# Four attention layers on eight cores: two-pass scores in the third layer, a new order in the local layer, and split column terms in the second

### What is the reference?

```python
# x: (2, 32, 32, 768) float32; 12 heads of 64, 1024 tokens per image
x = x + local_attention(gn(x))          # layer 0: 7x7 window, 4 key/value heads, no bias
x = x + attention(gn(x), rel_h, rel_w)  # layer 1: full, relative position terms
x = x + attention(gn(x))                # layer 2: full, no position terms
x = x + attention(gn(x), rel_h, rel_w)  # layer 3: full, relative position terms
# gn: group norm over 32 groups of 24 channels and all tokens, no scale or shift
# attention with position terms:
#   q, k, v = x @ w_qkv + b
#   logits[(h,w),(i,j)] = q.k / 8 + q.Rh[h,i] + q.Rw[w,j]
#   out = softmax(logits) @ v, then @ w_proj + b_proj
```

### What does the change do?

In the layer without position terms (the third) the upper and lower 64 rows both get the queries, the keys' high part stands in the upper rows and their low part in the lower; two products replace three. The fourth layer gets its one-hot rows back. In the local layer GpSimd makes the rounded queries instead of ScalarE, VectorE takes each maximum before the rest of its step, and from group 10 on the values alternate between two banks. In the second layer the column term of one row becomes two products of six heads each, written to different partitions, and ScalarE reads one of them.

```diff
+BARE = (False, False, True, False)
+OUT_BANKS0 = 10
+        def value_bank(kind, i):
+            return pjb if kind == 0 and i >= OUT_BANKS0 and i % 2 else pvb
...
@@ sync
+                        if BARE[u.layer - 1]:
+                            sp.dma_start(probs[D:P, 0, :], onehot_in).then_inc(S["onehot_in"], 16)
...
@@ tensor, rel_row
-                    pe.matmul(scb[D + SIDE:P, r % 4, 0:HEADS * SIDE], rel_all[:, 1, r, :],
-                              heads[0:D, :, r:TOK:SIDE], start=True, stop=True).then_inc(S["rel_ps"], 1)
+                    half = HEADS // 2
+                    pe.matmul(scb[D + SIDE:P, r % 4, 0:half * SIDE], rel_all[:, 1, r, :],
+                              heads[0:D, 0:half, r:TOK:SIDE], start=True, stop=True)
+                    pe.matmul(scb[SIDE:D, r % 4, 0:half * SIDE], rel_all[:, 1, r, :],
+                              heads[0:D, half:HEADS, r:TOK:SIDE], start=True, stop=True).then_inc(S["rel_ps"], 1)
@@ tensor, score
+                        if BARE[u.layer]:
+                            pe.matmul(psum, q_high, ma[:, kv % 3, keys], start=True, stop=False)
+                            mm = pe.matmul(psum, q_low, ma[:, kv % 3, keys], start=False, stop=True)
+                            continue
                         pe.matmul(psum, q_high, ma[:, kv % 3, keys], start=True, stop=False)
                         pe.matmul(psum, q_low, ma[:, kv % 3, keys], start=False, stop=False)
                         mm = pe.matmul(psum, q_high, ml[:, kv % 3, keys], start=False, stop=True)
@@ tensor, values
+                    bank = value_bank(kind, i)
                     if g % OUT_TILES[kind] == 0:
-                        pe.wait_ge(S["o_dve"], u.at("o_dve", g // OUT_TILES[kind]))
+                        two = kind == 0 and i > OUT_BANKS0
+                        pe.wait_ge(S["o_dve"], u.at("o_dve", i - 1 if two else i))
...
@@ scalar
+                    if BARE[u.layer]:
+                        act.activation(x[D:P, n, 0, cols], bank, ACT.Identity, bias=bq8[0:D, n:n + 1], scale=SCALE)
...
                         act.activation(heads[D:D + SIDE, :, r * SIDE:(r + 1) * SIDE],
                                        scb[D:D + SIDE, r % 4, 0:HEADS * SIDE].rearrange("k (n w) -> k n w", w=SIDE),
+                                       ACT.Copy, scale=1.0 / SCALE)
+                        act.activation(heads[D + SIDE:P, half:HEADS, r:TOK:SIDE],
+                                       scb[SIDE:D, r % 4, 0:half * SIDE].rearrange("k (n h) -> k n h", h=SIDE),
                                        ACT.Copy, scale=1.0 / SCALE).then_inc(S["relh_done"], 1)
...
-                for k in range(3):
+                for k in range(3 if kind else 0):
                     set_high(k)
...
-                    if u.set_at(s) is not None:
+                    if kind and u.set_at(s) is not None:
                         set_high(u.set_at(s))
@@ vector
+                    low_part = ma[D:P, head % 3, cols] if BARE[u.layer] else ml[0:D, head % 3, cols]
...
+                    dve.wait_ge(S["onehot_in"], u.at("onehot_in", 16))
+                    for i in range(3):
+                        dve.tensor_copy(ma[D:P, i, :], probs[D:P, 0, :]).then_inc(S["onehot_back"], 1)
...
-                        dve.tensor_scalar(heads[D + SIDE:P, :, r:TOK:SIDE],
+                        dve.tensor_scalar(heads[D + SIDE:P, 0:half, r:TOK:SIDE],
...
+                    if kind == 0 and s < u.tiles:
+                        reduce(s)
                     if 1 <= s <= u.tiles:
                         invert(s - 1)
                     if u.out_of(s - 1) is not None:
                         out_add(u.out_of(s - 1))
                     fill(s)
-                    if s < u.tiles:
+                    if kind and s < u.tiles:
                         reduce(s)
@@ gpsimd
-                if kind == 1 and not REL[u.layer]:
...
-                    pool.memset(heads[D:P], 0.0).then_inc(S["rel_zero"], 1)
...
+                def set_high(k):
+                    if k >= 3:
+                        pool.wait_ge(S["score_ps"], u.at("score_ps", (k - 2) * PARTS[kind]))
+                    wide = PARTS[kind] * P
+                    part = k * PARTS[kind] % HT[kind] * P
+                    pool.tensor_copy(sa[:, k % 3, 0:wide],
+                                     heads[:, head_at(kind, k * PARTS[kind] // HT[kind]), part:part + wide]) \
+                        .then_inc(S["s_high"], 1)
...
                     if u.set_at(s) is not None:
+                        if kind == 0:
+                            set_high(u.set_at(s))
                         set_low(u.set_at(s))
```

More of the change, by code:

```diff
@@ L132 @@
     "rel_ps": (0, SIDE, 0, OWN_ROWS), "relh_done": (0, SIDE, 0, OWN_ROWS), "relw_done": (0, SIDE, 0, OWN_ROWS),
-    "rel_zero": (0, 0, 1, 0),
+    "onehot_in": (0, 0, 0, 16), "onehot_back": (0, 0, 0, 3),
     "s_high": by_kind(*SETS), "s_low": by_kind(*SETS),
@@ L614, in score @@
                         pe.wait_ge(S["s_low"], u.at("s_low", part + 1))
+                    if g == 0 and RAISED["onehot_back"][u.layer]:
+                        pe.wait_ge(S["onehot_back"], u.at("onehot_back", 3))
                     if t == 0:
@@ L650, in values @@
                     pe.wait_ge(S["low_done"], u.at("low_done", (g + 2) * BANKS[kind]))
+                    i = g // OUT_TILES[kind]
+                    bank = value_bank(kind, i)
                     if g % OUT_TILES[kind] == 0:
-                        pe.wait_ge(S["o_dve"], u.at("o_dve", g // OUT_TILES[kind]))
+                        two = kind == 0 and i > OUT_BANKS0
+                        pe.wait_ge(S["o_dve"], u.at("o_dve", i - 1 if two else i))
+                        if kind == 0 and i == OUT_BANKS0 + 1:
+                            pe.wait_ge(S["k_low"], u.at("k_low", 4 * KV[kind]))
                     if t == 0 and kv % 2 == 0:
@@ L667, in values @@
                                 src = flat[:, base + both[0] * width + at:base + both[0] * width + at + P]
-                            mm = pe.matmul(pvb[:, 0, col + both[0] * P:col + (both[-1] + 1) * P],
+                            mm = pe.matmul(bank[:, 0, col + both[0] * P:col + (both[-1] + 1) * P],
                                            vop[:, kv // 2 % 2, kt, kv % 2].rearrange("p a d -> p (a d)"), src,
@@ L850, in unit @@
                         act.wait_ge(S["relw_done"], u.at("relw_done", SIDE))
-                    elif kind:
-                        act.wait_ge(S["rel_zero"], u.at("rel_zero", 1))
-                    else:
+                    elif kind == 0:
                         act.wait_ge(S["mask_in"], u.at("mask_in", 16))
@@ L873, in out_read @@
                     act.wait_ge(S["value_ps"], u.at("value_ps", (i + 1) * OUT_TILES[kind] // 2))
-                    act.activation(x[e * D:(e + 1) * D, n, 0, at:at + wide], pvb[0:D, 0, 0:wide],
+                    act.activation(x[e * D:(e + 1) * D, n, 0, at:at + wide], value_bank(kind, i)[0:D, 0, 0:wide],
                                    ACT.Copy).then_inc(S["o_act"], 1)
@@ L1104, in q_read @@
                     dve.wait_ge(S["q_ps"], u.at("q_ps", i + 1))
+                    if BARE[u.layer]:
+                        dve.tensor_scalar(x[D:P, n, 1, cols], bank, SCALE, bq8[D:P, n:n + 1], ALU.mult, ALU.add)
                     dve.tensor_scalar(x[0:D, n, 1, cols], bank, SCALE, bq8[D:P, n:n + 1],
@@ L1111, in k_read @@
                     dve.wait_ge(S["k_high"], u.at("k_high", 4 * n + 2 * h + e + 1))
-                    dve.scalar_tensor_tensor(ml[0:D, head % 3, cols], bank[e * D:(e + 1) * D, :],
+                    low_part = ma[D:P, head % 3, cols] if BARE[u.layer] else ml[0:D, head % 3, cols]
+                    dve.scalar_tensor_tensor(low_part, bank[e * D:(e + 1) * D, :],
                                              par[e * D:(e + 1) * D, u.layer % 2, 1, n:n + 1],
@@ L1146, in unit @@
                         dve.wait_ge(S["rel_ps"], u.at("rel_ps", r + 1))
-                        dve.tensor_scalar(heads[D + SIDE:P, :, r:TOK:SIDE],
-                                          scb[D + SIDE:P, r % 4, 0:HEADS * SIDE].rearrange("k (n h) -> k n h", h=SIDE),
+                        half = HEADS // 2
+                        dve.tensor_scalar(heads[D + SIDE:P, 0:half, r:TOK:SIDE],
+                                          scb[D + SIDE:P, r % 4, 0:half * SIDE].rearrange("k (n h) -> k n h", h=SIDE),
                                           1.0 / SCALE, None, ALU.mult).then_inc(S["relw_done"], 1)
@@ L1197, in out_add @@
                     dve.wait_ge(S["o_act"], u.at("o_act", i + 1))
-                    dve.tensor_tensor(o, pvb[D:P, 0, 0:wide], o, ALU.add).then_inc(S["o_dve"], 1)
+                    dve.tensor_tensor(o, value_bank(kind, i)[D:P, 0, 0:wide], o, ALU.add).then_inc(S["o_dve"], 1)
                 def pair_low(j):
@@ L1291, in unit @@
                     split_low(u, place)
-                if kind == 1 and not REL[u.layer]:
```

(9 more changed lines are left out.)

### Where does the old version spend its time?

The page is one execution under the profiler, slowest core; times in us unless marked ns, Lnnn a source line. Parts: engine busy times, 40 slices in busy tenths (PEclk is TensorE's granted clock), DMA queues, the critical chain, the costliest instruction groups (busy, mean ns, idle before and its releaser), DMA issues.

```text
span 1739.2 us, 23970 instructions; the slowest of 8 cores (1724.6 to 1739.2 us)
## 1 busy us (share of the span) xinstructions
PE 1629.1 (94%) x9116; PEld 1368.0 (79%) x9116; DVE 1037.7 (60%) x1768; ACT 925.0 (53%) x1703; POOL 556.6 (32%) x483
## 2 busy tenths in 40 slices
PE   5899887999999999999999999999999999799997
PEld 4678876875388888888877778888888888688876
DVE  6226777533456766667865247667667875644553
ACT  2247776223366666667832256666666752355552
POOL 0135452211133343333411253333433422223320
PEclk9888899999999999999999999999999999889999
DMA  3410001420000000000023110000000013210002
GB/s 117 114 37 1 1 1 34 155 70 28 11 18 10 10 19 10 10 10 1 1 100 119 47 36 10 10 10 10 19 10 1 1 34 103 67 38 28 28 10 55
DMA packets 20914, 60.58 MB, mean 35 GB/s; under 512 B 2912, under 2 KB 3936, under 8 KB 20672
## 3 DMA queue, kind: packets, MB, share of 16 engines
q1 hardware_dynamic: 17648, 51.44, 10.0%
q10 hardware_dynamic: 3152, 7.61, 1.2%
HBM read 51.96 MB, written 7.08 MB: 34 GB/s over the span
## 4 chain that ended last, share of the span: by engine, by line
PE 77%; DVE 9%; ACT 7%; issue 4%; DMA 2%; POOL 1%; SPq 0%; ACTq 0%; DVEq 0%
PE pvb L668 12%; PE ptb L643 10%; PE scb L626 5%; PE scb L628 5%; PE scb L627 5%; PE pjb L423 5%; PE pjb L424 4%; PE pjb L425 4%; PE scb L423 3%; PE scb L424 3%; PE scb L425 3%; PE scb L702 3%; DVE negmax L1174 3%; PE scb L703 3%; PE scb L704 3%
## 5 line engine op out<-in xcount | busy, mean ns | idle before, releaser
L1318 POOL TENSOR_SCALAR probs<-probs,rinv 128x1024 f32<-128x1024 f32 (+2 forms) x312 | 296.4, 950 | 608.9 <-DVE rinv L1179 608.8
L1174 DVE TENSOR_REDUCE negmax<-scb 128x1 f32<-128x1024 f32 (+2 forms) x312 | 312.7, 1002 | 197.0 <-PE scb L628 194.5
L904 ACT ACTIVATE high<-ptb 128x512 fp32r<-128x512 f32 (+2 forms) x528 | 279.3, 572 | 228.9 <-PE ptb L643 227.2
L1187 DVE TENSOR_TENSOR low<-ptb,high 128x512 fp32r<-128x512 f32 (+2 forms) x528 | 326.3, 651 | 19.6 <-ACT high L904 17.6
L911 ACT ACTIVATE probs<-scb,negmax 128x1024 f32<-128x1024 f32 (+2 forms) x312 | 295.0, 946 | 65.8 <-DVE negmax L1174 64.0
L1281 POOL TENSOR_TENSOR wlow<-wraw,whigh 128x768 fp32r<-128x768 f32 x82 | 151.3, 1846 | 482.7 <-ACT whigh L752 482.4
L643 PE MATMUL ptb<-ident,probs 128*128 128x128 f32 x1992 | 278.5, 278 | 20.6 <-DVE low L1187 20.5
L643 PEld LDWEIGHTS ptb<-ident,probs 128*128 128x128 f32 x1992 | 236.4, 142 | 63.3 <-issue 23.3
L668 PE MATMUL pvb<-high,vop 128*128 128x256 f32 (+1 forms) x1032 | 267.0, 295 | 17.9 <-DVE x L1198 10.2
L668 PE MATMUL pvb<-low,vop 128*128 128x256 f32 (+1 forms) x1032 | 255.4, 285 | 0.0
L626 PE MATMUL scb<-ma,sa 128*128 128x512 f32 (+2 forms) x528 | 213.2, 404 | 5.4 <-ACT probs L911 5.2
(11 more groups left out here) (135 smaller groups left out, 2393.9 us busy)
## 6 DMA issues: line engine op xcount, KB each, us to landing
wraw<-wq_in SPq DMA_DIRECT2D x24, 384.0 KB, 3.9
wraw<-wo_in SPq DMA_DIRECT2D x24, 384.0 KB, 4.6
wraw<-wk_in SPq DMA_DIRECT2D x20, 384.0 KB, 3.2
wraw<-wv_in SPq DMA_DIRECT2D x20, 384.0 KB, 3.2
x_mid<-x ACTq DMA_DIRECT2D x12, 512.0 KB, 5.1
probs<-x_mid SPq DMA_DIRECT2D x12, 512.0 KB, 5.4
x<-xT_in SPq DMA_DIRECT2D x6, 512.0 KB, 10.4
x<-mask_in SPq DMA_DIRECT2D x1, 3072.0 KB, 20.1
```

Of the source, the lines that this page charges most:

```text
L904: act.activation(split_of(high, kind, g, cols), bank_of(kind, g, b, cols), ACT.Copy).then_inc(S["high_done"], 1)
L1174: dve.tensor_reduce(negmax[:, g % COLS:g % COLS + 1], score_of(kind, g, t), AX.X, ALU.max, negate=True).then_inc(S["max_done"], 1)
L1187: dve.tensor_tensor(split_of(low, kind, g, cols), bank_of(kind, g, b, cols), split_of(high, kind, g, cols).bitcast(F32), ALU.subtract) \
L1318: pool.tensor_scalar(prob, prob, rinv[:, g % COLS:g % COLS + 1], 1.0, ALU.mult, ALU.mult) \
```

### What were the times without the change?

| | before |
|---|---|
| median of 3 runs | 1765.95 us (1735.97 to 1897.84) |
| the profiled execution: its time / span of its slowest core | 1740.98 us / 1739.2 us |
| TensorE busy | 1629.1 us (94%) |
| VectorE / ScalarE / GpSimd busy | 1037.7 (60%) / 925.0 (53%) / 556.6 us (32%) |
| mean granted clock, cores 0 to 7 | 0.963 to 0.982 |
| a stretch of the first layer's tiles, 240 to 300 us | PE busy 47.84, DVE 42.78, ACT 41.95, POOL 22.97 us; clock 0.91 |
| a stretch of the third layer's tiles, 1200 to 1300 us | PE busy 98.56, DVE 69.91, ACT 65.58, POOL 38.97 us; clock 1.00 |

### What was predicted before the run?

TensorE was taken as the bound, busy 98.6 of 100 us in the third layer, and to stay so. From an undisturbed 1740: 1740 - 44 - 21 - 10 + 2 = 1667 us, range 1640 to 1702 us.

### What happened to the run time?

New time over old: 0.9564, so faster.

The changed kernel is faster: 0.9564 of the time of the kernel before, with a 95% interval of 0.9536 to 0.9592. It took 1658.3 to 1660.0 us; the fastest execution of the kernel before took 1733.4 us. 1667 us had been forecast, with 1640 to 1702 us as the range.

What follows compares the result with a forecast made beforehand.

Steps and rivals of the forecast that it cites:

- 10 us: First layer: second value bank from group eleven, earlier maxima and 24 copies off ScalarE win some 10 us of its stage.
- 21 us: Second layer: column terms halved and side by side take 2.6 us less per group of four rows, 8 groups, 21 us.
- the term of 44 us: Third layer: 96 tiles each lose two score products of 0.227 us, 44 us of TensorE time, all on the path.
- not 2 us: Fourth layer: copying the one-hot rows back adds 2 us.
- The strongest way to the other side: Clock gate bites in third layer too: at 0.87 its 350 us become 400, total about 1745 us; within 2%: 0.04.

### Why was the prediction right in its sum and wrong in two of its terms?

**The outcome.** The kernel takes 0.956 of its former time, some 74 us less on one core, from three stages in nearly equal parts: 26 us in the first layer's tiles, 25 us ahead of the second layer's tiles, 27 us in the third layer's tiles. The forecast of 1667 us (measured 1658.3 to 1660.0 us) came from 10, 21 and 44 us. That the total came close is luck: one term was 16 us too small and another 17 us too large.

**First layer: 26 us and not 10, and the main cause was not seen.** The forecast gave 10 us to the second value bank, the earlier maxima and the copies taken off ScalarE together, and sized them by TensorE's waits for the value bank, the scaled probabilities and the low part. The main cause is the place of the row maximum in VectorE's step. With the maximum alone put back to its old place the stage took 167.4 us, against 142.6 us changed and 168.8 us before, all on a core at a clock of 0.97; with only the earlier maximum kept it took 150.5 us at 0.99. So the maximum alone brings an estimated 16 to 18 us. At equal clock the second bank undone cost 6 us, the copies put back on ScalarE 5 us, and both together 10.5 us, about what was forecast for all three parts. The mechanism stands in the timeline of the kernel before (core 0), and could have been read there:

```profile
205.03 0.16 DVE L1179 RECIPROCAL rinv<-rsum 128x1 f32<-128x1 f32 x1
...
205.64 0.69 DVE L1198 TENSOR_TENSOR x<-pvb,x 64x512 f32<-64x512 f32 x1 [0.45 <-ACT x L874]
206.37 0.56 DVE L1174 TENSOR_REDUCE negmax<-scb 128x1 f32<-128x384 f32 x1
...
207.02 0.58 ACT L911 ACTIVATE probs<-scb,negmax 128x384 f32<-128x384 f32 x1 [1.00 <-DVE negmax L1174]
...
207.73 0.16 DVE L1179 RECIPROCAL rinv<-rsum 128x1 f32<-128x1 f32 x1 [0.34 <-ACT probs L911]
207.81 0.54 DVE L1174 TENSOR_REDUCE negmax<-scb 128x1 f32<-128x384 f32 x1
```

VectorE made the inverse of one tile before the maximum of the next. The inverse waits for the exponential, the exponential for the maximum, and the next maximum for the inverse: a loop that no engine's load shows. The runs show it too: VectorE's inverse waited 24.9 us for the exponential in this stage before (63 times), 30.6 us with the maximum alone put back (81 times), and not at all in the changed kernel. From the inverse at 207.73 back to the maximum at 206.37 and on to the next at 207.81 it is 1.44 us, and every fourth tile adds the addition of the values, which waits for ScalarE itself and pushes the maximum to 206.37, 1.2 us behind the inverse. The stage's mean was 168.8 / 95 = 1.78 us a tile. All four engines sat idle part of the time (TensorE was busy 31.7 of 40 us from 200 to 240 us, core 0, at a clock of 1.00). With the maximum first, the next exponential no longer waits for the last one's inverse. TensorE's waits for the bank, the probabilities and the low part (10.3, 12.3 and 12.7 us in the stage on core 4) fell to 3.2, 0 and 3.4 us. They were for the most part ends of this loop; only the bank's was a cause as well, worth the 6 us.

**Second layer: the mechanism was right, and the size came close because two errors nearly cancel.** The forecast was that two half-wide column terms in different array columns run at the same time and each takes half of the undivided one's time, 21 us. They do run at the same time, but a record of a half follows the last after 0.37 us and not 0.33: a group of four rows takes 3.08 us instead of 5.25, which is 8 x 2.17 = 17 us and 4 us less than forecast. What was not forecast is the clock. With undivided products it was 0.89 to 0.94 in this stretch on every core, with dips in which the products behind a group followed each other every 0.43 us and not every 0.23 us, that is, at 1.2 and not 2.4 GHz, while TensorE worked without a pause; with the divided ones it was 1.00 on six cores and 0.96 on two. From the first to the last column product it took 61.7 us before and 39.8 us after on the typical core, 22 us less, of which the clock is by difference (21.9 - 17.4) 4 to 5 us, an estimate. With the undivided products put back into the changed kernel the dips came back, and the whole way from the first layer's last tile to the second layer's first took 191.7 us again on the median core, against 192.2 us before and 168.0 us changed. About 2 of these 24 us lie outside the column products and are not explained.

**Third layer: the term of 44 us was 27.** The forecast took each removed product at its distance of 0.227 us, 192 times, and argued from sums per tile (3.7 us of TensorE against 2.9 us of VectorE) that TensorE remains the bound everywhere. The step that failed is that one. TensorE's busy time did fall by 40.5 us, but 13.4 us of idle time came back, at a clock of 1.00. A mean over a tile hides that steps differ. The trace names the new waits: 8.4 us more for the low part to be read out of the transpose bank, 4.8 us for the values out of the projection bank. Of these 13.2 us, 9.3 fall into ten steps, two for each of five pairs, in which VectorE also reads the next pair's keys or values: in the one it reads the keys (1.5 us), takes the maximum (1.2 us) and only then reads the low part (0.7 us for the first half), and TensorE waits 1.57 us where it waited 0.68; in the other TensorE waits 0.97 us where it did not wait. The other 3.9 us come in the last pair, where TensorE has no products for a next one. It looks like a matter of the order of dependent steps more than of load, though no run removed the waits. Taking 0.48 us of VectorE work from each of the 96 tiles gave 3 us; shortening the readings on both engines gave 4 us in all. Moving the maximum either way made the stage longer: behind the low parts by 112 us, to the start of the step by 22 to 24 us. That no engine but TensorE has much work per tile is thus not enough to call removed TensorE time a gain. Which order, or how many banks, would give back the other 13 us was not found; and the 3 us between 43.6 and 40.5 us of busy time are open. An estimate has the right size: TensorE stops 21 times and not 6, and at each stop its last product shows its 0.39 us instead of the distance of 0.23, and eight transposes behind it take 1.16 us instead of 1.03; 15 x 0.29 = 4 us.

**Fourth layer: nothing, not 2 us.** The stretch ahead of its tiles took 130.9 us before and after, so copying the one-hot rows back is hidden.

**The strongest way to the other side** was a clock that falls in the third layer because its array rows are now full. It did not happen: 1.00 before and after. The 0.8 to 0.9 that was read for the first layer is that of the slowest core before (0.81 to 0.91); on core 4 the first layer's tiles had 0.97, before and after.

### What carries over to other kernels?

Before a wait of the busiest engine is taken for a cause, follow one tile round the in-order engines and add up the loop it makes through them (here maximum, exponential, inverse, next maximum); moving one instruction in VectorE's step gave some 16 to 18 of 26 us, while the bank that TensorE seemed to wait for gave 6. When work is taken from an engine that is 99% busy, look at the single steps, not at the mean step, for what ends last there: here 9 of the 13 us lost came from ten steps in which VectorE had extra work. The best place of an instruction is not the same in two stages: the maximum at the head of the step was worth 25 us in the first layer, where four tiles of scores are in flight, and cost 22 us in the third, where two are. Whether that number is the reason was not tested. Last, a stage of two kernels is compared on cores with the same clock in that stage: 0.97 and 0.99 were 2.5 us apart here, half of what the moved copies are worth.

### What did the runs show of the hardware that was not expected?

- Two products with strided moving data, side by side in different array columns of the same rows, run at once. A record of 192 columns took 0.37 us, about a tenth more than half of the 0.65 us that the undivided record of 384 took, while the row term's records ran in a third group of columns every 0.32 to 0.33 us.
- The granted clock depended on which products stood in the stretch: 0.89 to 0.94 from the first to the last column product with undivided column terms, on all eight cores of two kernels, and 1.00 (six cores) or 0.96 (two) with divided ones, though TensorE had no idle time in either.
- Halving the columns of the low part shortened it on VectorE from 0.68 to 0.41 us, not to half; ScalarE's high part went from 0.60 to 0.38 us.
